# A DRAM table with four blocks side by side, read by one broadcast DMA per half

**Trace summary.** How to read it: one execution, slowest core, us unless ns; L and a number is a source line. 1 busy time by engine, 2 the same in 40 slices (tenths; PEclk the granted TensorE clock), 3 DMA queues, 4 the chain that set the end, 5 groups by cost and what they waited for, 6 DMA issues and landing times.

```text
span 11655.9 us, 90013 instructions
## 1 busy us (share of the span) xinstructions
PE 7827.1 (67%) x29200; PEld 2857.3 (25%) x29328; DVE 7694.1 (66%) x8445; ACT 5196.7 (45%) x7939; POOL 7444.5 (64%) x3085
## 2 busy tenths in 40 slices
PE   5666666766666766666766666666667666667644
PEld 2222222222222222222222222222222222222211
DVE  2566666667666767666767666767667676667653
ACT  2444444544444544444444445444445444445432
POOL 0566666676666666667676666666666666666674
PEclk8788888888888888888888888888888888888866
DMA  2344444344434344344343443444443444343432
GB/s 54 86 94 99 97 100 98 92 96 99 95 95 101 91 101 94 92 96 100 88 103 92 99 98 92 96 98 96 99 99 92 97 98 94 92 102 93 101 88 57
DMA packets 660998, 1094.25 MB, mean 94 GB/s; under 512 B 70744, under 2 KB 205584, under 8 KB 660496
## 3 DMA queue, kind: packets, MB, share of 16 engines
q1 hardware_dynamic: 660528, 1088.50, 39.3%
HBM read 909.53 MB, written 178.78 MB: 93 GB/s over the span
## 4 chain that ended last, share of the span: by engine, by line
issue 42%; POOL 24%; PE 11%; DMA 10%; ACT 6%; DVE 5%; SPq 2%; POOLq 0%; ACTq 0%; DVEq 0%
POOL state L1331 14%; POOL state L1343 10%; DMA crow<-bc_rows 7%; PE mb L650 4%; DVE state L1125 3%; DMA qk_parts<-parts 2%; PE hb L650 1%; PE yb L672 1%; ACT dk L913 1%; PE hb L837 1%; ACT prob L1061 1%; PE hb L852 1%; SPq L632 1%; SPq L630 1%; DVE parts L1258 1%
## 5 line engine op out<-in xcount | busy, mean ns | idle before, releaser
L1343 POOL TENSOR_TENSOR state<-urep,brow 128x1024 f32<-128x1024 f32 x1536 | 3782.0, 2462 | 3404.9 <-DMA urep<-delta_input 2105.4
L1125 DVE TENSOR_TENSOR_SCAN state<-dk,state 128x512 f32<-128x512 f32 x3072 | 3607.1, 1208 | 1349.1 <-POOL state L1343 768.9
L1331 POOL TENSOR_TENSOR state<-state,crow 128x1024 f32<-128x1024 f32 x1536 | 3764.5, 2451 | 751.3 <-DVE state L1125 641.3
L913 ACT ACTIVATE dk<-drep,aneg 128x511 f32<-128x511 f32 x3072 | 2072.9, 687 | 3200.5 <-DVE state L1125 2990.6
L672 PE MATMUL yb<-state,sum 128*32 128x512 f32 x6144 | 989.5, 722 | 1401.6 <-POOL state L1331 1401.2
L650 PE MATMUL mb<-xn,win 128*128 128x512 f32 x1536 | 963.2, 759 | 364.7 <-ACT delta_pad L937 147.1
L1258 DVE TENSOR_REDUCE parts<-hb 128x1 f32<-128x128 f32 (+3 forms) x2048 | 846.4, 481 | 522.6 <-PE hb L818 522.5
L816 PE MATMUL hb<-kst,qst 96*128 96x128 bf16 (+3 forms) x2048 | 608.3, 362 | 559.3 <-DMA kst<-qk_parts 484.1
L1061 ACT ACTIVATE prob<-hb 128x512 f32<-128x512 f32 (+1 forms) x1408 | 724.1, 560 | 275.4 <-PE hb L839 269.9
L650 PE MATMUL mb<-xc,wxd 128*128 128x512 f32 (+1 forms) x1152 | 643.3, 687 | 284.4 <-ACT xc L955 145.5
L837 PE MATMUL hb<-qst,kst 128*128 128x384 bf16 (+3 forms) x1920 | 535.3, 330 | 232.7 <-ACT prob L1061 221.6
(11 more groups left out here) (157 smaller groups left out, 10611.3 us busy)
## 6 DMA issues: line engine op xcount, KB each, us to landing
brow<-bc_rows SPq DMA_DIRECT2D x768, 256.0 KB
drep<-delta_input SPq DMA_DIRECT2D x768, 256.0 KB, 7.6
urep<-delta_input SPq DMA_DIRECT2D x768, 256.0 KB, 7.6
crow<-bc_rows SPq DMA_DIRECT2D x768, 256.0 KB
qst<-qk_parts SPq DMA_DIRECT2D x192, 256.0 KB, 9.2
delta_input<-mA SPq DMA_DIRECT2D x96, 512.0 KB, 2.9
delta_input<-delta_pad SPq DMA_DIRECT2D x96, 512.0 KB, 8.7
qk_parts<-parts SPq DMA_DIRECT2D x32, 1152.0 KB, 8.6
```

The costliest lines, as they stand in the source:

```text
L913: act.activation(dk[:, half, 1:T], drep[bh][:, b + half, 1:T], ACT.Exp, scale=aneg[:, l, g, k:k + 1]).then_inc(u_decay, 1)
L1125: dve.tensor_tensor_scan(v, dk[:, half, :], v, 0.0, ALU.mult, ALU.add).then_inc(u_scanned, 1)
L1331: pool.tensor_tensor(v[:], v[:], over_halves(crow[c % 2][:]), ALU.mult).then_inc(u_weighed, 1)
L1343: pool.tensor_tensor(state[u % NR][:], urep[bh][:, b:b + 2, :], over_halves(brow[c % 2][:]), ALU.mult).then_inc(u_driven, 1)
```

**Old kernel.**

- time before, median of 3 runs: 11650.13 us (11634.4 to 11651.28)
- profiled execution, its own time: 11657.69 us
- its span: 11655.9 us
- busy PE / VectorE / ScalarE / GpSimd: 67% / 66% / 45% / 64%
- DMA queue of the kernel, share of 16 engines: 39.3%, 1088.50 MB
- GpSimd product `state<-urep,brow` (L1343): 3782.0 us busy, 1536 times 2462 ns
- GpSimd idle before it until `urep` had landed: 2105.4 us in 192 waits
- VectorE scan (L1125): 3607.1 us busy, 3072 times 1208 ns
- ScalarE idle until `drep` had landed: 208.4 us in 79 waits

**Task.**

```python
proj  = xc @ wx                                   # xc: (t, D)
delta = softplus(proj[..., :D])
Bi, Ci = proj[..., D:D + N], proj[..., D + N:]    # N = 16 states
A     = -exp(a_log)                               # (D, N)
a_bar = exp(delta[..., None] * A)
b_bar = delta[..., None] * Bi[:, :, None, :]
# over t, for every channel and state:
h = a_bar * h + b_bar * xc[..., None]
y = sum(h * Ci, over the states) + dskip * xc
```

**Modification.** The DRAM table gets the shape [2, 2, half, 32, 4 x 512] in place of [2, 2, 256, 512]: the four blocks of 32 channels of a half lie side by side in a row of 8 KB. A store of one tensor is now two DMAs, one per half, whose DRAM side is ordered block, channel, time. Each of `drep` and `urep` is read for a half by one DMA of 1 MB with a source broadcast over the four quarters, in place of four DMAs of 256 KB. The semaphore counts follow.

```diff
-        du_dram = nc.dram_tensor("delta_input", [2, 2, D, T], F32).ap()
+        du_dram = nc.dram_tensor("delta_input", [2, 2, HF, Q, 4 * T], F32).ap()
...
             def m_put(i, l, k):
                 e = RANK[i, l]
                 sp.wait_ge((m_delta, m_inp)[k], e + 1)
-                sp.dma_start(du_dram[e % 2, k].rearrange("(h p) t -> p h t", p=P), (mA[:], delta)[k]
-                             ).then_inc((d_out, u_out)[k], 16)
+                for h in range(HF):
+                    sp.dma_start(du_dram[e % 2, k, h].rearrange("d (b t) -> b d t", b=4), (mA[:], delta)[k][:, h, :]
+                                 ).then_inc((d_out, u_out)[k], 16)
 
             def m_spread(i, l, bh):
                 e = RANK[i, l]
-                sp.wait_ge(d_out, 16 * (e + 1))
+                sp.wait_ge(d_out, 32 * (e + 1))
                 if e > 0:
                     sp.wait_ge(u_decay, HF * (NS * (e - 1) + 8 * (bh + 1)))
-                for j in range(4):
-                    sp.dma_start(drep[bh][j * Q:(j + 1) * Q], du_dram[e % 2, 0, bh * P:(bh + 1) * P, :].rearrange(
-                        "(b p) t -> p b t", p=Q)).then_inc(d_in[bh], 16)
-                sp.wait_ge(u_out, 16 * (e + 1))
+                sp.dma_start(drep[bh][:].rearrange("p b t -> p (b t)"), du_dram[e % 2, 0, bh].rearrange(
+                    "d (o x) -> o d x", o=1).broadcast_to([4, Q, 4 * T])).then_inc(d_in[bh], 16)
+                sp.wait_ge(u_out, 32 * (e + 1))
                 if e > 0:
                     sp.wait_ge(u_driven, NS * (e - 1) + 8 * (bh + 1))
-                for j in range(4):
-                    sp.dma_start(urep[bh][j * Q:(j + 1) * Q], du_dram[e % 2, 1, bh * P:(bh + 1) * P, :].rearrange(
-                        "(b p) t -> p b t", p=Q)).then_inc(u_in[bh], 16)
+                sp.dma_start(urep[bh][:].rearrange("p b t -> p (b t)"), du_dram[e % 2, 1, bh].rearrange(
+                    "d (o x) -> o d x", o=1).broadcast_to([4, Q, 4 * T])).then_inc(u_in[bh], 16)
...
-                    act.wait_ge(d_in[bh], 64 * (e + 1))
+                    act.wait_ge(d_in[bh], 16 * (e + 1))
...
-                    act.wait_ge(u_out, 16 * e)
+                    act.wait_ge(u_out, 32 * e)
...
-                dve.wait_ge(d_out, 16 * begins_before(i, l))
+                dve.wait_ge(d_out, 32 * begins_before(i, l))
...
-                    pool.wait_ge(u_in[bh], 64 * (e + 1))
+                    pool.wait_ge(u_in[bh], 16 * (e + 1))
```

**Effect.** New time over old: 1.1848, so slower.

The changed kernel takes 13797.14 us (median of 4 runs, 13774.13 to 13814.63) against 11645.35 us before: a ratio of 1.1848, 95% interval [1.1827, 1.1869], 2152 us more. The forecast was 14,050 us in a range from 12,900 to 15,200.

The account below looks back on a forecast made before the run. The prediction took the transfers GpSimd awaits for urep to pace the scan, now on four engines: 15 us more per first half and 10 per second, 96 phases x 25 us = 2400 us, giving 14,050 us, range 12,900 to 15,200.

Parts of the forecast that it names:

- Reads on four engines: New drep and urep reads, outer dimension four like brow and crow, were expected on four engines of sixteen, at 102 GB/s.
- Stores on four engines as well: New stores were expected on four engines too, their DRAM side beginning with the four blocks; no row showed it.
- The two sizes: Added time per phase from transfers at 102 GB/s: about 15 us in the first half, 10 us in the second.
- 2 us to land: First half of a phase: some 2 us for landing, added to 36 us for moving 3.67 MB.
- 3 for other loads: Second half of a phase: about 3 us for other loads, added to 26 us for two reads and two rows.
- 25 us by 96 phases: Whole scan: 25 us more in each of 96 phases, 2400 us in all; slower had chance 0.90.
- The way to the other side: Reads still on sixteen engines: 1.2 us of issue saved per read in 192 half phases, about 11,420 us; faster, chance 0.07.

**Why the forecast came true, and what in it was off.**

The main cause is that the new transfers use four of the sixteen DMA engines. The broadcast puts a dimension of 4 outermost in the read, and the store's DRAM side begins with its 4 blocks. The kernel before with only that order of its reads changed, same bytes and rows of 2 KB, took 12907 us, 1273 more; a kernel with the new table and its 8 KB rows, but 32 outermost in every DMA, took 11667 us, a ratio of 1.0029 to the kernel before.

**Reads on four engines: right, and shown.** The forecast took this from the `brow` and `crow` reads, which have the same outer dimension and moved at a share of 0.26 and 102 GB/s. In the changed kernel, stretches of the `urep` reads show 0.25 and 106 GB/s; with an outer dimension of 2 they show 0.12 and 49 GB/s, and the kernel takes 17436 us. The Trainium skill says it in "DMA: Bandwidth & Descriptors", section "Rules for kernel authors": an outermost dimension below 16, a leading broadcast for one, confines the DMA to at most that many engines. The shares of 0.26 and 0.12 agree.

**Stores on four engines as well: right, though it was only inferred.** With 32 outermost in the reads and 4 only in the stores, the stores, a `brow` and a `crow` move at a share of 0.26 and the kernel takes 12370 us, 703 more than with 32 outermost everywhere. Narrow reads (4 outermost; wide is 32) are the larger part: alone, in the change's form, they cost 1816 us.

**The two sizes: too small for the first half, about right for the second, there partly by luck.** For the first half of a phase the forecast took 36 us for 3.67 MB at 102 GB/s and 2 us to land, 15 more than before; the path from the store to the product grew by 18.0 us in the mean (22.7 to 40.7). The rate was right and the start too short: the first store landed 6.4 us after its issue, 3.8 more than its 0.26 MB take at 102 GB/s, and the other 3.41 MB followed in 34.2 us, at 100 GB/s. The 2 us had come from no row. For the second half it took 26 us and 3 for other loads, against 19.2 in one phase before, so 10 more; the mean path from the `drep` read to the product grew by 10.7 (21.5 to 32.2). Both ends were low. The 3 us for other loads had come from no row either; what the runs show is that `drep` in 8 KB rows starts slowly there, 13.4 us from the landing ahead of it to its own, where the four DMAs with 2 KB rows took 10.7.

**The step that was missing: what comes back elsewhere.** The forecast multiplied 25 us by 96 phases and stopped at 2400. GpSimd's wait for `urep` did grow by more, 2716.6 us. But its waits for TensorE to free a state buffer shrank from 909.1 to 419.3 us, and those for `crow` from 103.4 to 9.2, 584 us together, and the span grew by 2147.7. That 14,050 lies so near to 13,797 is luck in part: a first half sized too small and a return left out cancelled. Why the wait for TensorE shrinks is not shown. It is not just that a longer wait for `urep` lets TensorE catch up: with only the stores narrow GpSimd waited 686 us longer for `urep` than with 32 outermost everywhere, and for TensorE 897.8 us against 894.7. It shrank only in the four kernels with narrow reads, to between 305 and 464 us.

**The way to the other side, 11,420 us from cheaper issue if all sixteen engines are used: not borne out as far as it was tried.** The forecast's rival counted 1.2 us of issue saved per read. With 8 KB rows and 32 outermost in every DMA there was no gain, 11667 us against 11634. That run kept four issues per read, so a single wide DMA of 1 MB, with the channel outermost and the copies inside, was not tried.

**Parts do not add up on shared engines.** Narrow stores cost 703 us beside wide reads and 314 beside narrow ones, 7.1 and 3.3 us in the first half of each phase. The 3.8 between the two fit what the first `drep` read gains: behind narrow stores it landed 10.6 us after the transfer ahead of it, behind wide ones, with its slow start, 14.4.

**What to carry to other kernels.**

Before four DMAs are merged into one, look at the outermost dimension of both sides of the new one: the number of engines came from it here, and one of 4 cost 18% where the bytes stayed the same. A DMA share that stood near 0.25 or 0.12 while a transfer was waited for was the sign in the profile. When a longer wait is summed up over phases, ask which other waits of the same engine will shrink. The `brow` and `crow` reads have 4 outermost in the kernel before as well, at a share of 0.26; making them wide was not tried.

**What was not expected of the hardware.**

Sixteen engines did not read four times as fast as four. With 32 outermost the reads moved 197, 205 and 254 GB/s in three microseconds on end, 219 in the mean, at shares from 0.94 to 1.20; on four engines the narrow reads moved 106. That is twice as much on four times the engines. It holds for these reads: a stretch with a store moved 371 GB/s at a share of 0.98 in the kernel before. What holds the reads back no run shows. In the same way the queue's 1088 MB took 39.3% of sixteen engines' time before and 25.1% of a longer span after, 0.393 x 11655.9 x 16 = 73,300 engine-us against 55,400. A lower DMA share after a change is not a sign of less waiting.
